# Second norm split into f16 parts before its transposes, in a fused attention and feed-forward block

**Trace summary.** The page is one execution under the profiler, slowest core; times in us unless marked ns, Lnnn a source line. Parts: engine busy times, 40 slices in busy tenths (PEclk is TensorE's granted clock), DMA queues, the critical chain, the costliest instruction groups (busy, mean ns, idle before and its releaser), DMA issues.

```text
span 232.2 us, 6688 instructions; the slowest of 8 cores (228.5 to 232.2 us)
## 1 busy us (share of the span) xinstructions
PE 218.6 (94%) x2556; PEld 164.0 (71%) x2556; DVE 147.2 (63%) x463; ACT 155.3 (67%) x422; POOL 91.0 (39%) x145
## 2 busy tenths in 40 slices
PE   5869798899799999999999999999999999999995
PEld 5835355556488888885688888866888885588863
DVE  2898588887856576869996865588757205700004
ACT  3697668687778769986779698886877641133310
POOL 6712858779587547954323203231221110000000
PEclk9999799999979999999999999999999999999999
DMA  6969858627743662544113200001100000110002
GB/s 125 229 118 232 226 141 211 200 93 224 224 144 97 200 179 81 134 106 125 48 45 71 71 3 3 0 3 45 48 1 3 4 0 0 48 45 3 0 0 90
DMA packets 12335, 21.01 MB, mean 91 GB/s; under 512 B 2256, under 2 KB 2512, under 8 KB 12304
## 3 DMA queue, kind: packets, MB, share of 16 engines
q1 hardware_dynamic: 12304, 20.60, 32.9%
HBM read 13.38 MB, written 2.10 MB: 67 GB/s over the span
## 4 chain that ended last, share of the span: by engine, by line
PE 82%; DVE 8%; issue 2%; ACT 2%; DMA 2%; POOL 2%; SPq 1%; POOLq 0%; DVEq 0%
PE f_bank L961 36%; PE f_bank L980 10%; PE o_bank L1008 9%; PE t_bank L1067 8%; PE s_bank L1113 6%; PE f_bank L1035 3%; PE m_bank L940 3%; DVE masked L814 2%; DMA keys<-packed_k 2%; PE m_bank L916 2%; PE f_bank L1026 1%; PE t_bank L1026 1%; PE f_bank L989 1%; SPq L424 1%; DVE packed_q L737 1%
## 5 line engine op out<-in xcount | busy, mean ns | idle before, releaser
L814 DVE CUSTOM_DVE_ANT_0 masked<-s_bank,mask 128x256 f32<-128x256 f32 (+1 forms) x128 | 61.5, 486 | 21.0 <-PE s_bank L1113 18.9
L629 ACT ACTIVATE probs_t<-t_bank 128x256 f32<-128x256 f32 (+1 forms) x128 | 54.9, 436 | 8.9 <-PE t_bank L1067 8.1
L515 POOL TENSOR_SCALAR_AFFINE_SELECT probs_t<-probs_t 128x512 f32<-128x512 f32 x48 | 31.8, 677 | 70.3 <-ACT probs_t L629 70.3
L599 ACT ACTIVATE hq<-f_bank,b_sb 128x256 fp8e4<-128x256 f32 x64 | 30.5, 476 | 34.4 <-PE f_bank L961 34.2
L647 ACT ACTIVATE masked<-masked,nbias 128x256 f32<-128x256 f32 (+1 forms) x80 | 44.6, 557 | 0.5 <-DVE nbias L814 0.4
L1113 PE MATMUL s_bank<-keys,queries 96*128 96x256 f16 (+1 forms) x128 | 39.0, 305 | 6.0 <-DVE keys L687 2.3
L1067 PE MATMUL t_bank<-queries,keys 128*128 128x128 f16 x320 | 39.5, 222 | 0.4 <-ACT queries L633 0.4
L961 PE MATMUL f_bank<-xt_hi,w_hi 128*128 128x256 f16 x256 | 38.4, 273 | 0.1
L961 PE MATMUL f_bank<-xt_hi,w_lo 128*128 128x256 f16 x256 | 38.4, 273 | 0.0
L961 PE MATMUL f_bank<-xt_lo,w_hi 128*128 128x256 f16 x256 | 38.4, 272 | 0.0
L1067 PEld LDWEIGHTS t_bank<-queries,keys 128*128 128x128 f16 x320 | 24.0, 98 | 14.7 <-issue 6.1
(11 more groups left out here) (120 smaller groups left out, 282.8 us busy)
## 6 DMA issues: line engine op xcount, KB each, us to landing
w_raw<-in_L_ffn_w SPq DMA_DIRECT2D x16, 256.0 KB, 3.7
y<-in_L_ffn_w SPq DMA_DIRECT2D x16, 256.0 KB, 3.1
x<-in_x SPq DMA_DIRECT2D x8, 256.0 KB, 4.4
ctx_sb<-in_ctx SPq DMA_DIRECT2D x8, 256.0 KB, 4.2
queries<-packed_q SPq DMA_DIRECT2D x14, 128.0 KB, 2.4
out_y<-y SPq DMA_DIRECT2D x7, 256.0 KB, 2.0
keys<-packed_k SPq DMA_DIRECT2D x12, 128.0 KB, 2.9
queries<-packed_q SPq DMA_DIRECT2D x14, 64.0 KB, 2.2
```

What stands on the lines that cost most here:

```text
L515: nc.gpsimd.affine_select(out=corner, in_=corner, compare_op=ALU.is_ge, fill=0.0, base=0, pattern=[[0, GRP], [-1 if before else 1, P]], ch ...
L599: nc.scalar.activation(hq[:, f, s % 2, :], f_bank[(f + 1) % 2][:, 0:HALF * P], ACT.Relu, bias=b1_sb[:, f:f + 1], saturate=False).then_inc( ...
L629: nc.scalar.activation(probs_t[:, u % PROBS, h % GRP, 0:width * P], tile[:, 0:width * P], ACT.Exp, scale=SCALE).then_inc(expt_done, 1)
L814: nc.vector.tensor_tensor_reduce(masked[:, m % 3, 0:width * P], tile[:, 0:width * P], mask[:, col:col + width * P], scale, BIG, ALU.add, A ...
```

**Old kernel.**

- median of 3 runs: 233.05 us (232.85 to 236.06)
- the profiled execution: time, span of its slowest core: 233.89 us, 232.2 us
- busy: TensorE, VectorE, ScalarE, GpSimd: 218.6, 147.2, 155.3, 91.0 us
- share of TensorE in the chain that ended last: 82%
- TensorE busy, 0 to 80 / 80 to 180 / 180 to 232 us: 69.4 / 100.0 / 49.2 us
- GpSimd busy, 0 to 80 / 80 to 180 / 180 to 232 us: 52.4 / 36.7 / 2.0 us
- TensorE idle until the second norm was ready (L940): 0.8 us, once, at 63.5 us
- ScalarE idle until the norm was transposed (L640): 12.0 us in 7 waits
- VectorE idle until ScalarE had written xt_hi (L788): 9.6 us in 8 waits
- granted clock, mean of the slowest core: 0.985

**Reference program.**

```python
# x, ctx: (16, 512, 512); 16 heads of 32; local window 128; hidden width 2048
x = x + tanh(g_xattn[0]) * attention(layernorm(x), ctx, ctx)      # softmax over |i - j| <= 128
x = x + tanh(g_ffn[0]) * ffn(layernorm(x), w1, b1, w2, b2)

def ffn(x, w1, b1, w2, b2):
    h = relu(x @ w1.T + b1)                                       # f32 accuracy
    out = float_quantize(h, 4, 3) @ float_quantize(w2, 4, 3).T + float_quantize(b2, 5, 10)
    return float_quantize(out, 5, 10)
```

**Modification.** The second norm is split before it is transposed: ScalarE writes its f16 rounding into `x_split[:, 0]`, GpSimd the f16 remainder into `x_split[:, 1]`, both in SBUF, in slot `XT_SPLIT_AT` (the slot that `XT_AT` was). TensorE transposes both parts, eight f16 transposes in place of four f32 ones, one slot later. VectorE moves all eight with one copy into `xt`, in the slot behind. `FFN_AT` and what is derived from it follow `XT_AT`, so the feed-forward work and the loads of w2 are one slot later too.

```diff
-XT_AT = NORM2_AT + 1
+XT_SPLIT_AT = NORM2_AT + 1
+XT_AT = XT_SPLIT_AT + 1
 ...
 FFN_AT = HEADS * (HALF - 1) + XT_AT + 2        # unchanged line
-        xt_hi = sb("xt_hi", [P, DC, 2, HALF, P], F16)
-        xt_lo = sb("xt_lo", [P, DC, 2, HALF, P], F16)
+        x_split = sb("x_split", [P, 2, D], F16)
+        xt = sb("xt", [P, 2 * DC, 2, HALF, P], F16)
...
+                for n in due(t, XT_SPLIT_AT):                              # GpSimd
+                    pool.wait_ge(x_hi_done, n + 1)
+                    nc.gpsimd.tensor_tensor(x_split[:, 1, :], norm2[:, n % 2, :], x_split[:, 0, :],
+                                            ALU.subtract).then_inc(x_lo_done, 1)
...
-                for n in due(t, XT_AT):                                    # ScalarE
-                    act.wait_ge(xT_done, n + 1)
-                    if n >= 2 * HALF:
-                        act.wait_ge(ffn1_done, FT * (n // HALF - 1))
-                    nc.scalar.activation(xt_of(xt_hi, n), m_bank[:].rearrange("p (c t) -> p c t", c=DC),
-                                         ACT.Copy).then_inc(xt_hi_done, 1)
+                for n in due(t, XT_SPLIT_AT):
+                    act.wait_ge(norm2_done, n + 1)
+                    if n > 0:
+                        act.wait_ge(xT_done, n)
+                    nc.scalar.activation(x_split[:, 0, :], norm2[:, n % 2, :], ACT.Copy).then_inc(x_hi_done, 1)
...
                 for n in due(t, NORM2_AT):                                 # VectorE
                     dve.wait_ge(rstd2_done, n + 1)
                     if n >= 2:
-                        dve.wait_ge(xT_done, n - 1)
+                        dve.wait_ge(x_lo_done, n - 1)
...
-                for n in due(t, XT_AT):
-                    dve.wait_ge(xt_hi_done, n + 1)
-                    nc.vector.tensor_tensor(xt_of(xt_lo, n), m_bank[:].rearrange("p (c t) -> p c t", c=DC),
-                                            xt_of(xt_hi, n), ALU.subtract).then_inc(xt_lo_done, 1)
+                for n in due(t, XT_AT + 1):
+                    dve.wait_ge(xT_done, n + 1)
+                    if n >= 2 * HALF:
+                        dve.wait_ge(ffn1_done, FT * (n // HALF - 1))
+                    nc.vector.tensor_copy(xt[:, :, n // HALF % 2, n % HALF, :], split_rows(m_bank)).then_inc(xt_copied, 1)
...
-                            pe.wait_ge(norm2_done, n + 1)                  # TensorE
-                        src = out_t[:] if kind == "out" else norm2[:, n % 2, :]
-                        for c in range(DC):
-                            last = nc.tensor.transpose(m_bank[:, c * P:(c + 1) * P], src[:, c * P:(c + 1) * P], ident[:])
-                        last.then_inc(outT_done if kind == "out" else xT_done, 1)
+                        pe.wait_ge(x_lo_done, n + 1)
+                        for part in range(2):
+                            for c in range(DC):
+                                last = nc.tensor.transpose(split_rows(m_bank)[:, part * DC + c],
+                                                           x_split[:, part, c * P:(c + 1) * P], ident16[:])
+                        last.then_inc(xT_done, 1)
...
-                        w, xt = ((w1_hi, xt_hi), (w1_hi, xt_lo), (w1_lo, xt_hi))[i // DC]
+                        w, at = ((w1_hi, 0), (w1_hi, DC), (w1_lo, 0))[i // DC]
```

More of the change, by code:

```diff
@@ L270, in flamingo_block @@
         rstd2_done, norm2_done = sem("rstd2_done"), sem("norm2_done")
-        xT_done, xt_hi_done, xt_lo_done = sem("xT_done"), sem("xt_hi_done"), sem("xt_lo_done")
+        x_hi_done, x_lo_done = sem("x_hi_done"), sem("x_lo_done")
+        xT_done, xt_copied = sem("xT_done"), sem("xt_copied")
         ffn1_done, hq_done, ffn2_done = sem("ffn1_done"), sem("hq_done"), sem("ffn2_done")
@@ L306, in q_rows_of @@
             return 16 * sum(1 if i < Q_DIRECT else 4 for i in range(n % QUERIES, n + 1, QUERIES))
-        def xt_of(xt, n):
-            return xt[:, :, n // HALF % 2, n % HALF, :]
         selects = []
@@ L893, in wait_m_bank @@
                     else:
-                        pe.wait_ge(xt_lo_done, n + 1)
+                        pe.wait_ge(xt_copied, n + 1)
             def wait_t_bank(k):
@@ L930, in m_bank_jobs @@
                         transpose_pairs(m_bank, q_split[:, n % 2]).then_inc(qT_done, 1)
-                    else:
-                        if kind == "out":
-                            pe.wait_ge(out_copied, n + 1)
-                        else:
-                            pe.wait_ge(norm2_done, n + 1)
-                        src = out_t[:] if kind == "out" else norm2[:, n % 2, :]
-                        for c in range(DC):
-                            last = nc.tensor.transpose(m_bank[:, c * P:(c + 1) * P], src[:, c * P:(c + 1) * P], ident[:])
-                        last.then_inc(outT_done if kind == "out" else xT_done, 1)
+                    elif kind == "out":
+                        pe.wait_ge(out_copied, n + 1)
+                        for c in range(DC):
+                            last = nc.tensor.transpose(m_bank[:, c * P:(c + 1) * P], out_t[:, c * P:(c + 1) * P], ident[:])
+                        last.then_inc(outT_done, 1)
+                    else:
+                        pe.wait_ge(x_lo_done, n + 1)
+                        for part in range(2):
+                            for c in range(DC):
+                                last = nc.tensor.transpose(split_rows(m_bank)[:, part * DC + c],
+                                                           x_split[:, part, c * P:(c + 1) * P], ident16[:])
+                        last.then_inc(xT_done, 1)
             def ffn(t, part):
@@ L952, in ffn @@
                             if f == 0:
-                                pe.wait_ge(xt_lo_done, HALF * (s + 1))
+                                pe.wait_ge(xt_copied, HALF * (s + 1))
                             if s == 0:
@@ L959, in ffn @@
                                 pe.wait_ge(y16_done, HALF * (s - 1) + f + 1)
-                        w, xt = ((w1_hi, xt_hi), (w1_hi, xt_lo), (w1_lo, xt_hi))[i // DC]
+                        w, at = ((w1_hi, 0), (w1_hi, DC), (w1_lo, 0))[i // DC]
                         last = nc.tensor.matmul(f_bank[(f + 1) % 2][:, 0:HALF * P], w[:, i % DC, f * P:(f + 1) * P],
-                                                xt[:, i % DC, s % 2].rearrange("p t c -> p (t c)"),
+                                                xt[:, at + i % DC, s % 2].rearrange("p t c -> p (t c)"),
                                                 start=(i == 0), stop=(i == 3 * DC - 1))
```

**After the run.** Change in run time: +3.2%.

The changed kernel took 241.58 us (median of 4 runs, 241.07 to 242.41) against 232.97 us before: ratio 1.032, 95% interval [1.027, 1.037], slower. All ratios here compare undisturbed executions only, of a kernel and of the kernel before measured beside it, so they aren't the quotient of the medians. The profiled execution took 242.41 us, with a span of 240.7 us on its slowest core and spans of 237.5 to 240.7 us (before 228.5 to 232.2 us).

A forecast was written before the change was run, and what follows sets the result against it. TensorE was taken as the bound: always busy from 80 to 180 us, then carrying nearly the whole chain of waits. The later slot (+0.76 us) and last block (+0.25) gave +1.0 us: 233.9 us, range 232.2 to 236.0.

The forecast's parts named there:

- Eight f16 transposes cost as much as four f32 ones: TensorE's transposes of a norm: eight f16 take 0.45 us, four f32 also 0.45 us, so the change there is 0.
- One later slot costs 0.76 us: Feed-forward work: one slot of four second-layer matmuls (0.86 us) lands at the end, the emptied slot perhaps 0.1 us shorter.
- Its time is hidden while a slot of about 1.2 us is granted for it: GpSimd's new subtraction, 1.16 us, eight times: claimed hidden within its slot, the slot itself being the cost.
- A wait of some 0.65 us in the last block: TensorE waits for data ready at 200.8, replacing a gap of about 0.4 us before the first-layer matmuls: +0.25 us.
- A few tenths returned as VectorE and ScalarE stop stalling on each other: Second norm, before 80 us: VectorE and ScalarE no longer stall on each other, which may return a few tenths.
- the rival of the prediction: Early stage bound by VectorE's and ScalarE's stalls; freeing them returns 2 us in the first blocks, for 232.0 us.

**Why the prediction missed.**

The kernel became 3.2% [2.7, 3.7] slower because TensorE, whose queue is in order, stands still until GpSimd has made the f16 remainder of the norm: in blocks 0, 1, 2 and 7, 6.1 to 7.9 us per core. With GpSimd's subtraction left out, and the eight transposes and the later slots kept, the ratio to the kernel before was 0.997, interval [0.992, 1.001] (medians 233.9 and, measured beside it, 233.7 us). Arranged by TensorE's mean wait for the parts of the norm:

| kernel | mean wait, 8 cores | ratio to before |
|---|---|---|
| changed, subtraction left out | 0 us | 0.997 |
| changed, subtraction by VectorE | 1.8 us | 1.006 |
| changed, first in GpSimd's slot, second weights a slot later | 3.4 us | 1.015 |
| changed, first in GpSimd's slot | 4.8 us | 1.023 |
| changed | 6.7 us | 1.032 |

From the first row to the last the time rises by 0.0352 x 233 = 8.2 us, for 6.7 us of wait. The two rows with the subtraction moved forward keep GpSimd's load as it is: with nothing ahead of the subtraction, 3.4 of the 6.7 us of wait are still there. So about half of the wait is GpSimd's queue, and half is the length of the subtraction itself, behind ScalarE's 0.63 us.

Point by point:

- Eight f16 transposes cost as much as four f32 ones. Right: 0.45 us (207.96 to 208.41), against 0.45 us before.
- One later slot costs 0.76 us. Right in kind and about in size: the kernel before with that alone was 0.5% [0.1, 0.8] slower, 1.1 us.
- "Its time is hidden while a slot of about 1.2 us is granted for it", of GpSimd's 1.16 us. This step failed, and it is the miss. It set the length of the operation against the slot and took the queue as free when the half (ScalarE's f16 rounding) arrives. In the same slot, in blocks 0 to 3, stands the keys' remainder (1.15 us), and in block 1 one slot ahead a cast of the second weights that waits for its DMA. On the slowest core the half of block 1 was ready at 66.19 us, the subtraction began at 68.46 and TensorE idled 2.83 us. Putting the subtraction first in its slot brought the ratio from 1.032 to 1.023, moving the second weights behind it as well to 1.015; the wait of block 1 went from 2.8 over 2.1 to 0.6 us in the mean of the cores. What was left, 3.4 us per core, came with nothing ahead in the queue: 0.63 and 1.16 us in a row are more than one short slot. In block 7 GpSimd was idle when the half arrived and TensorE waited 1.28 us. In blocks 3 to 6 the time was hidden, as the prediction had it for all: TensorE came 2.2 to 3.2 us after ScalarE's start in blocks 4 to 6, and in block 3, where the keys' remainder stood ahead, 2.4 us (core 4).
- A wait of some 0.65 us in the last block, partly paid for by a gap that disappears (+0.25 us in the sum). The gap did disappear: six second-layer matmuls (208.41 to 209.70) covered VectorE's copy (208.61 to 209.30). The wait was 1.28 us: the subtraction took 1.66 us, beside a VectorE operation with both inputs in SBUF that began 0.10 us earlier and ran 0.75 us. The Trainium skill, SBUF — State Buffer, "Who interferes with whom", says that such a VectorE instruction contends with a GpSimd instruction that reads SBUF. The traces agree: 1.66 against 1.16 us here, and in the kernel with VectorE's subtraction 0.97 us against 0.69 beside GpSimd's keys' remainder. That is 0.5 us of one wait, and no kernel took the VectorE operation away.
- A few tenths returned as VectorE and ScalarE stop stalling on each other. More came: the change without the subtraction stands 0.8% under the later slot alone (0.997 against 1.005), about 1.9 us. With the later slot alone TensorE still waited 1.1 us for the norm in block 1; with the later transposes that wait is gone. The clock was better too: (1 - granted clock) x span, mean of the cores of the profiled executions, was 0.2 us against 1.5. How the 1.9 us divide was not isolated. So the rival of the prediction, 2 us returned in the first blocks, had its size about right, and the waits hid it; that it comes from VectorE and ScalarE freed of each other is not shown.
- The range (232.2 to 236.0) had no room for waits that add up over blocks, nor for the clock. TensorE's granted clock over 60 to 80 us, where block 1 waits, was 0.83 on five cores and 0.91 on three; before it was 0.91 on five and 1.00 on three. Worked out from mean clock and span of all cores, (1 - clock) x span is 4.0 us after and 1.5 before. So, as an estimate, up to 2.5 us of the loss is added time at half clock (1.2 GHz of 2.4); some of it falls into the waits, so the two don't simply add up. In the kernel with the subtraction first and the second weights later, where block 1's wait is 0.6 us, seven of eight cores had a mean of 1.00 from 60 to 80 us. No run separates the clock's share.

Was this to be seen before? The signs of the queue were: GpSimd was busy 52.4 of the first 80 us, and the code puts the keys' remainder ahead in the very same slot. The Trainium skill, PSUM — Partial Sum Buffer, "Engine vs sequencer instructions", calls the queues of ScalarE, VectorE and GpSimd strict FIFO. The traces agree: the subtraction began at 68.46 us, when the one ahead of it ended, 2.3 us after its data were ready. For the length of the operation itself the prediction had the sum: for the last block it set ScalarE's split and GpSimd's subtraction, in a row, against TensorE's arrival; it did not do so for blocks 0 to 2.

GpSimd's added load by itself, an equal subtraction that nobody waits for, made the kernel before 0.6% [0.2, 1.0] slower. That is more than nothing and was not in the sum; it is not the main cause: the place in GpSimd's queue and the length were those of the changed kernel, and no engine waited for the result. That test stood on the kernel before; the load was not tried unwaited on the changed kernel.

**What to carry to other kernels.**

When a step moves to another engine ahead of an in-order engine that bounds the kernel, price the arrival of its result and not its busy time: list what stands ahead of it in that engine's queue, block by block, waits for DMA included, add its own length and that of the step whose result it needs, and compare the sum with the moment at which the bounding engine asks. An engine with 39% busy time had long lines exactly in the blocks that mattered. Here the cheap remedies were the order within the slot and another engine; with either the loss shrank, yet no kernel tried with the full computation was faster than the one before.

**What was not expected of the hardware.**

- Eight 128x128 f16 transposes occupy TensorE for 0.45 us, exactly as four f32 ones: halving the width and doubling the count buys nothing.
- Behind an idle of 2.83 us TensorE ran at half clock on the slowest core until about 76 us: eight transposes 1.01 instead of 0.61 us, and eight first-layer matmuls 1.71 us (71.74 to 73.45) instead of 0.87 (209.70 to 210.57). The length of that one idle doesn't decide it: in the changed kernel the transposes ran at half clock behind 2.12 us on core 4 and at full clock behind 2.62 us on core 1, whose clock was 0.50 only from 71 us on. The kernel before, without these waits, shows the half clock on five cores as well (core 1: 0.50 from 64 to 66 us, with TensorE busy 2.5 of the 4 us before).
- GpSimd's 128x512 subtraction took 1.15 to 1.17 us in seven blocks and 1.65 us in the eighth, on every core, where VectorE ran a two-input SBUF operation beside it.
